# One more bank for the maxima of an attention, one bank less for its projections and rotations

## What was changed

ring1 and pair become one tensor of four banks. The maxima use three of them in turn, and proj, rep and rot use the fourth, named half. Each of these steps is split into two: q and k for proj and rep, the product with the cosine and that with the sine for rot. The second step of each waits until the first has been read. Each half has a slot of its own, so that other steps lie between the halves.

```diff
@@
-        put(b - 40, "proj", it, 0)
-        put(b - 34, "proj", it, 1)
+        for n, slot in enumerate((40, 38.5, 34, 32.5)):
+            put(b - slot, "proj", it, n)
@@
-        put(16 * g - 27, "rep", g)
+        put(16 * g - 28.2, "rep", g, 0)
+        put(16 * g - 27.2, "rep", g, 1)
         put(16 * g - 27, "mask", g)
         for h in range(HG):
             if KIND[g] == 0:
-                put(16 * g - 25 + 4 * h, "rot", g, h)
+                put(16 * g - 26.6 + 4 * h, "rot", g, 2 * h)
+                put(16 * g - 25.2 + 4 * h, "rot", g, 2 * h + 1)
                 put(16 * g - 23 + 4 * h, "rot_split", g, h)
@@
-        ring1 = bank("ring1", [P, 2, T])
+        ring13 = bank("ring13", [P, 4, T])
+        ring1, pair = ring13[:, 0:2, :], ring13[:, 2:4, :]
+        half = ring13[:, 3, :]
         ring2 = bank("ring2", [P, 2, T])
         acc = bank("acc", [P, T])
-        pair = bank("pair", [P, 2, T])
...
@@
                 if what == "proj":
 
                     act.wait_ge(pair_full, PAIR[step] + 1)
-                    act.activation(q_hi[:, n, :], pair[:, 0, :], ACT.Identity, bias=col(C_BQ if n else C_Z))
-                    act.activation(k_hi[:, n, :], pair[:, 1, :], ACT.Identity, bias=col(C_BK if n else C_Z))\
-                        .then_inc(hi_ready, 1)
+                    a = n // 2
+                    if n % 2 == 0:
+                        act.activation(q_hi[:, a, :], half, ACT.Identity, bias=col(C_BQ if a else C_Z)).then_inc(hi_ready, 1)
+                    else:
+                        act.activation(k_hi[:, a, :], half, ACT.Identity, bias=col(C_BK if a else C_Z)).then_inc(hi_ready, 1)
                 elif what == "rep":
                     act.wait_ge(pair_full, PAIR[step] + 1)
                     if g:
                         act.wait_ge(mask_ready, g)
-                    act.activation(qrep[0:96, g % 3, :], pair[0:96, 0, :], ACT.Copy)
-                    act.activation(krep[0:96, :], pair[0:96, 1, :], ACT.Copy).then_inc(pair_free, 1)
+                    if n == 0:
+                        act.activation(qrep[0:96, g % 3, :], half[0:96, :], ACT.Copy).then_inc(pair_free, 1)
+                    else:
+                        act.activation(krep[0:96, :], half[0:96, :], ACT.Copy).then_inc(pair_free, 1)
                 elif what == "prob":
 
                     i = g * 16 + n
@@
 
                     if g == 0 and n == 0:
                         pe.wait_ge(w_loaded, N_LOADS * 16)
-                    normed = hT0 if n else hT1
+                    a, of_k = n // 2, n % 2
+                    normed = hT0 if a else hT1
                     pe.wait_ge(misc_free, MISC["zT", g, 0] + 1)
                     pair_turn(step)
-                    pe.matmul(pair[:, 0, :], w_att[:, 1 - n, 0:P], normed[:, :], start=True, stop=True)
-                    pe.matmul(pair[:, 1, :], w_att[:, 1 - n, P:2 * P], normed[:, :], start=True, stop=True)\
+                    pe.matmul(half, w_att[:, 1 - a, of_k * P:(of_k + 1) * P], normed[:, :], start=True, stop=True)\
                         .then_inc(pair_full, 1)
                 elif what == "v":
                     token_major(step, hT0 if n else hT1, w_att[:, 1 - n, 2 * P:3 * P], P)
                 elif what == "rep":
 
                     pair_turn(step)
-                    pe.wait_ge(pair_free, PAIR["proj", g // GROUPS, KIND[g]] + 1)
+                    pe.wait_ge(pair_free, PAIR["proj", g // GROUPS, 2 * KIND[g] + 1] + 1)
                     gl, a = HEADS_OF[g], KIND[g]
-                    pe.matmul(pair[:, 0, :], strip[:, gl, 0:4, :], q_hi[:, a, :], start=True, stop=False)
-                    pe.matmul(pair[:, 0, :], strip[:, gl, 2:6, :], q_lo[:, a, :], start=False, stop=True)
-                    pe.matmul(pair[:, 1, :], strip[:, gl, 4:8, :], k_hi[:, a, :], start=True, stop=False)
-                    pe.matmul(pair[:, 1, :], strip[:, gl, 5:9, :], k_lo[:, a, :], start=False, stop=True)\
-                        .then_inc(pair_full, 1)
+                    if n == 0:
+                        pe.matmul(half, strip[:, gl, 0:4, :], q_hi[:, a, :], start=True, stop=False)
+                        pe.matmul(half, strip[:, gl, 2:6, :], q_lo[:, a, :], start=False, stop=True).then_inc(pair_full, 1)
+                    else:
+                        pe.matmul(half, strip[:, gl, 4:8, :], k_hi[:, a, :], start=True, stop=False)
+                        pe.matmul(half, strip[:, gl, 5:9, :], k_lo[:, a, :], start=False, stop=True).then_inc(pair_full, 1)
                 elif what == "rot":
 
                     pair_turn(step)
-                    pe.wait_ge(pair_free, PAIR["rep", g, 0] + 1)
+                    pe.wait_ge(pair_free, PAIR["rep", g, 1] + 1)
                     if g == 0:
                         pe.wait_ge(wpu_ready, 1)
-                    head = HEADS_OF[g] * HG + n
-                    q = qrep[0:96, g % 3, :]
-                    pe.matmul(pair[:, 0, :], wpu[0:96, head, 0:P], q, start=True, stop=True)
-                    pe.matmul(pair[:, 1, :], wpu[0:96, head, 64:192], q, start=True, stop=True).then_inc(pair_full, 1)
+                    head, at_half = HEADS_OF[g] * HG + n // 2, 64 * (n % 2)
+                    pe.matmul(half, wpu[0:96, head, at_half:at_half + P], qrep[0:96, g % 3, :], start=True, stop=True)\
+                        .then_inc(pair_full, 1)
                 elif what == "max":
 
                     h, t = n // TT, n % TT
@@
                         pe.wait_ge(mask_ready, g + 1)
                     if rel(g) and t == 0:
                         pe.wait_ge(uhi_ready, rel_count(g) * HG + h + 1)
-                    if r >= 2:
-                        pe.wait_ge(ring1_free, r - 1)
-                    ins = pe.matmul(ring1[:, r % 2, :], qrep[0:96, g % 3, t * P:(t + 1) * P],
+                    if r >= 3:
+                        pe.wait_ge(ring1_free, r - 2)
+                    ins = pe.matmul(ring13[:, r % 3, :], qrep[0:96, g % 3, t * P:(t + 1) * P],
                                     kmask[0:96, HG * (g % 3) + h, :], start=True, stop=not rel(g))
                     if rel(g):
-                        ins = pe.matmul(ring1[:, r % 2, :], u_hi[:, u_of(g), h, t * P:(t + 1) * P],
+                        ins = pe.matmul(ring13[:, r % 3, :], u_hi[:, u_of(g), h, t * P:(t + 1) * P],
                                         pos_hi[:, :], start=False, stop=True)
                     ins.then_inc(ring1_full, 1)
                 elif what == "shift":
@@
                 elif what == "proj":
                     dve.wait_ge(pair_full, PAIR[step] + 1)
                     dve.wait_ge(hi_ready, PROJ[step] + 1)
-                    dve.scalar_tensor_tensor(q_lo[:, n, :], pair[:, 0, :], col(C_BQ if n else C_Z),
-                                             q_hi[:, n, :].bitcast(F32), ALU.add, ALU.subtract)
-                    dve.scalar_tensor_tensor(k_lo[:, n, :], pair[:, 1, :], col(C_BK if n else C_Z),
-                                             k_hi[:, n, :].bitcast(F32), ALU.add, ALU.subtract).then_inc(pair_free, 1)
+                    a = n // 2
+                    if n % 2 == 0:
+                        dve.scalar_tensor_tensor(q_lo[:, a, :], half, col(C_BQ if a else C_Z),
+                                                 q_hi[:, a, :].bitcast(F32), ALU.add, ALU.subtract).then_inc(pair_free, 1)
+                    else:
+                        dve.scalar_tensor_tensor(k_lo[:, a, :], half, col(C_BK if a else C_Z),
+                                                 k_hi[:, a, :].bitcast(F32), ALU.add, ALU.subtract).then_inc(pair_free, 1)
                 elif what == "v":
                     misc_filled(step)
                     v = misc[:, :].rearrange("p (t h d) -> p t h d", t=TT, d=HD)
@@
                                                 ALU.add)
                     ins.then_inc(misc_free, 1)
                 elif what == "rot":
-                    k = rel_count(g) * HG + n
+                    k = rel_count(g) * HG + n // 2
                     dve.wait_ge(pair_full, PAIR[step] + 1)
-                    if k >= 2:
-                        dve.wait_ge(ulo_ready, k - 1)
-                    dve.tensor_tensor(rot_a[:, k % 2, :], pair[:, 0, :], cos_t[:, :], ALU.mult)
-                    dve.tensor_tensor(rot_b[:, k % 2, :], pair[:, 1, :], sin_t[:, :], ALU.mult)\
-                        .then_inc(pair_free, 1)
+                    if n % 2 == 0:
+                        if k >= 2:
+                            dve.wait_ge(ulo_ready, k - 1)
+                        dve.tensor_tensor(rot_a[:, k % 2, :], half, cos_t[:, :], ALU.mult).then_inc(pair_free, 1)
+                    else:
+                        dve.tensor_tensor(rot_b[:, k % 2, :], half, sin_t[:, :], ALU.mult).then_inc(pair_free, 1)
                 elif what == "max":
                     h, t = n // TT, n % TT
                     r = RING1[step]
                     dve.wait_ge(ring1_full, r + 1)
                     if n == 0 and g >= 2:
```

(8 more changed lines are left out.)

## The computation

```python
# plain attention
scores = jnp.einsum('bhqd,bhkd->bhqk', q, k) / np.sqrt(HEAD_DIM)
attn = jax.nn.softmax(scores, axis=-1)
out = jnp.einsum('bhqk,bhkd->bhqd', attn, v)
...
# attention with relative positions
ac = jnp.einsum('bihd,bjhd->bhij', q, k)
bd_full = jnp.einsum('bihd,phd->bhip', q, p)
bd = bd_full[:, :, jnp.arange(Ss)[:, None], rel]
att = jax.nn.softmax((ac + bd) * scale, axis=-1)
```

## Baseline

| what | value |
|---|---|
| median of 3 runs | 2164.27 us (2163.55 to 2166.57) |
| profiled execution: time, span | 2163.03 us, 2161.2 us |
| TensorE busy, share of the span | 1891.8 us, 88% |
| VectorE busy | 1354.2 us, 63% |
| ScalarE busy | 1126.9 us, 52% |
| GpSimd busy | 937.2 us, 43% |
| chain that ended last: TensorE, VectorE, GpSimd | 60%, 15%, 11% |

### One profiled run, no edit

One profiled execution on the slowest core, in us unless ns is written; L12 is line 12 of the kernel. 1 busy time (PEld: TensorE's weight loads), 2 busy tenths in 40 slices (PEclk: granted clock), 3 DMA queues, 4 the chain that ended last, 5 costly groups with the idle time before them and its releaser, 6 DMA issues.

```text
span 2161.2 us, 29142 instructions
## 1 busy us (share of the span) xinstructions
PE 1891.8 (88%) x9518; PEld 1247.9 (58%) x9518; DVE 1354.2 (63%) x2830; ACT 1126.9 (52%) x1956; POOL 937.2 (43%) x1115
## 2 busy tenths in 40 slices
PE   5999899999989998999899989999998594767784
PEld 2665576566656665666576556556664593444453
DVE  5556856685667566656856685667645244788743
ACT  1455555554545555555555555545546242888821
POOL 3332535254424443353435254515532345777324
PEclk9999999999999999999999999999999797888897
DMA  1000000000000000000000000000004674111123
GB/s 47 1 1 6 1 7 12 8 3 8 10 6 3 10 8 6 3 13 11 1 5 13 8 1 8 13 1 3 8 11 117 187 208 114 49 49 49 40 65 109
DMA packets 89711, 66.11 MB, mean 31 GB/s; under 512 B 11405, under 2 KB 81818, under 8 KB 89562
## 3 DMA queue, kind: packets, MB, share of 16 engines
q1 hardware_dynamic: 71866, 39.11, 6.5%
q0 software_dynamic: 10496, 21.58, 3.3%
q10 hardware_dynamic: 7200, 3.54, 0.6%
HBM read 35.67 MB, written 28.53 MB: 30 GB/s over the span
## 4 chain that ended last, share of the span: by engine, by line
PE 60%; DVE 15%; POOL 11%; issue 7%; SPq 3%; ACT 2%; DMA 2%; POOLq 0%; DVEq 0%; ACTq 0%
PE ring L1015 10%; PE acc L1055 10%; PE ring L1038 8%; POOL yg L695 6%; PE ring L1042 5%; PE ring L1043 5%; PE ring L1044 5%; DVE negmax L1483 5%; PE ring L1018 3%; DVE rot_a L1474 2%; DVE rot_b L1475 2%; PE misc L953 2%; SPq L522 2%; POOL xs L702 1%; PE misc L960 1%
## 5 line engine op out<-in xcount | busy, mean ns | idle before, releaser
L1483 DVE TENSOR_REDUCE negmax<-ring 128x1 f32<-128x512 f32 x1024 | 694.5, 688 | 442.6 <-PE ring L1015 248.1
L756 ACT ACTIVATE probs<-ring 128x512 f32<-128x512 f32 x1024 | 603.7, 597 | 608.5 <-PE ring L1044 409.2
L1015 PE MATMUL ring<-kmask,qrep 96*128 96x512 f32 x1024 | 455.7, 445 | 74.3 <-DVE negmax L1483 72.4
L1038 PE MATMUL ring<-qrep,kmask 128*128 128x512 f32 x1024 | 416.5, 407 | 10.6 <-ACT probs L756 8.8
L1015 PEld LDWEIGHTS ring<-kmask,qrep 96*128 96x128 f32 x1024 | 194.0, 189 | 284.0 <-DVE negmax L1483 156.1
L598 POOL TENSOR_TENSOR pool_spare<-neghalf 128x1 f32<-128x1 f32 x64 | 12.3, 192 | 585.0 <-ACT krep L749 582.9
L644 POOL TENSOR_TENSOR rot_a<-rot_a,rot_b 128x512 f32<-128x512 f32 x128 | 163.6, 1278 | 211.8 <-DVE rot_b L1475 211.4
L1055 PE MATMUL acc<-probs,vext 128*9 128x512 f32 x2048 | 250.8, 608 | 0.0
L1038 PEld LDWEIGHTS ring<-qrep,kmask 128*128 128x128 f32 x1024 | 195.2, 191 | 66.7 <-ACT qrep L765 14.8
L649 POOL TENSOR_TENSOR u_lo<-rot_a,u_hi 128x512 fp32r<-128x512 f32 x128 | 165.5, 1293 | 99.1 <-ACT u_hi L761 99.1
L1018 PE MATMUL ring<-pos_hi,u_hi 128*128 128x512 f32 x512 | 204.4, 399 | 0.0
(11 more groups left out here) (308 smaller groups left out, 2760.1 us busy)
## 6 DMA issues: line engine op xcount, KB each, us to landing
ys<-y_tm SPq DMA_DIRECT2D x40, 256.0 KB, 2.7
zin<-xs SPq DMA_DIRECT2D x120, 64.0 KB, 2.1
zin<-xs SPq DMA_DIRECT2D x40, 66.0 KB, 1.9
zin<-xs ACTq DMA_DIRECT2D x40, 64.0 KB, 2.5
xs<-zeros SPq DMA_DIRECT2D x33, 64.0 KB
x_in<-in_x SPq DMA_DIRECT2D x8, 256.0 KB, 2.8
xs<-xk,slots POOLq DMA_INDIRECT x128, 2.3
yg<-ys,slots POOLq DMA_INDIRECT x128, 2.6
```

Source lines behind the costliest of these rows:

```text
L756: act.activation(probs[:, i % NPROB, :], ring2[:, i % 2, :], ACT.Exp, scale=float(HD) ** -0.5).then_inc(ring2_free, 1)
L1015: ins = pe.matmul(ring1[:, r % 2, :], qrep[0:96, g % 3, t * P:(t + 1) * P], kmask[0:96, HG * (g % 3) + h, :], start=True, stop=not rel(g))
L1038: ins = pe.matmul(ring2[:, r % 2, :], kmask[:, HG * (g % 3) + h, at_keys], qrep[:, g % 3, :], start=True, stop=not rel(g))
L1483: dve.tensor_reduce(negmax[:, g % 2, t, h:h + 1], ring1[:, r % 2, :], AX.X, ALU.max, negate=True).then_inc(ring1_free, 1)
```

## A guess before measuring

TensorE was taken to bound the attention, with VectorE mattering only where it holds TensorE up. The terms 36 + 12 - 25 gave 23 us less, so 2141 us, with 2116 to 2163 as the range.

## On the chip

The edit hardly moved the run time (+0.33%).

The kernel became slower: 2173.53 us (2170.08 to 2177.03, 6 runs) against 2165.98 us (2163.55 to 2169.09, 6 runs). The ratio is 1.0033, interval 1.0018 to 1.0047. The profiled execution has a span of 2169.6 us, where the one before had 2161.2. The last matmul of the attention's output starts at 1684.0 us instead of 1674.3, and what follows takes 485.6 us instead of 486.9, so the loss lies in the attention.

The account below looks back on a forecast made before the run.

Parts of the forecast that it names:

- 48 won: Attention: TensorE time expected back, 36 us of short waits before the maxima's matmuls plus 12 us at layer norm and routing.
- 25 lost: Rotations: expected cost in us of the single bank, 0.2 us for each of the 128 rotations.
- TensorE sets the time of the attention, VectorE counts where it holds TensorE up: Attention: TensorE is busy about nine tenths of most slices; VectorE matters only where it holds TensorE up.
- The waits for VectorE's reductions, 72.4 us before the matmuls of the maxima, mostly vanish: Ring of the maxima: TensorE idled 72.4 us before score matmuls; most short waits from rotations and projections should vanish.
- Half of these waits, 36 us, and 12 more at the layer norm would be won by the bank and the split together: Maxima's waits: splitting 1.3 us of VectorE work plus a bank more lead wins 36 us; layer norm and routing 12.
- The single bank costs 0.2 us at each of 128 rotations, 25 us, and nothing elsewhere: Rotations: the second half waits until VectorE has read the first, with about one score tile of lead; 25 us lost.
- no work is added: All engines: matmuls, copies and products keep the same sizes and number.
- The second layer norm and the routing: VectorE is the limit, a third bank shifts it by one reduction: There VectorE is busy 12.52 of 13.50 us; a third bank shifts it by 0.688 us, winning perhaps 12 us.
- The way to the other side: every rotation costs TensorE a reduction of 0.688 us, 2204 us: Rotations: less lead costs 128 times 0.688, 88 us, less 48 won; 2204 us. Chance of over 0.2% slower: 0.12.

## Looking back

### Why the prediction was wrong

I had forecast 2141 us, 23 us less; the kernel became 7.5 us slower. The main cause is the single bank through which projections, repetitions and rotations now go. With the steps split and placed in the same way and two banks for the maxima, the kernel takes 2135.2 us if these steps have two banks in turn, and 2173.1 us if they have one: 38 us. The third bank for the maxima, which is what the single one paid for, gives nothing back: 2173.5 us with it, 2173.1 without. What the change wins is the split, 29 us (2164.2 to 2135.2 us, with new places for the steps but no change in the number of banks). 29 won, 38 lost and 0 for the third bank come to 9 us slower (7.5 in the runs of the two kernels side by side). The forecast had 48 won and 25 lost. Neither error alone turns the sign: with 48 won and 38 lost the kernel would be 10 us faster, with 29 won and 25 lost 4 us faster.

**TensorE sets the time of the attention, VectorE counts where it holds TensorE up.** Right. Between 16 and 1630 us TensorE was busy for 1513.9 us before and 1517.0 us after, VectorE for 1039.8 and 1033.9. The part behind the attention takes 487 us before and 486 after, so all the difference lies in the attention.

**The waits for VectorE's reductions, 72.4 us before the matmuls of the maxima, mostly vanish.** Right as to that wait, wrong as to the time. It fell to 3.3 us. But TensorE's waits in the attention fell only from 92.4 to 86.7 us. 31.0 us went to the second half of a rotation, which waits for the first, and 15.2 to the transposes of the maxima, which need the last reduction of a group however many banks there are. TensorE and VectorE walk through fixed lists. A third bank lets TensorE run one tile further ahead, until it comes to the next step that needs something of a late VectorE. And the waits are not where the loss shows: they are 5.7 us less in sum, while the attention took 9.7 us more and TensorE's busy time in it rose by 12 us, in which late starts and the lower clock are counted.

**Half of these waits, 36 us, and 12 more at the layer norm would be won by the bank and the split together.** This is one of the two steps that failed. The size was too large and its source in part wrong: 29 us were to be had in place of 48, and all of them without a third bank. With the steps split and two banks for the maxima the wait for the reductions went from 72.4 to 39.3 us. 12.9 us of that were seven stops of 1.85 us at the projections, whose two VectorE steps of 0.75 and 0.74 us had stood in a row, and 16.6 us lay near the rotations' products of 0.69 and 0.60 us. No run divides the 29 us between the split and the new places of the steps.

**The single bank costs 0.2 us at each of 128 rotations, 25 us, and nothing elsewhere.** This is the other step that failed, and the one where the loss lies. The rotations were put too high: with turns for the rotations alone the kernel went from 2135.2 to 2146.7 us, 11.5 us, 0.09 us each. The projections and repetitions had no term in the sum, and they cost 26.4 us (to 2173.1). Each group of heads has a repetition of q and one of k, and each round four halves of projections. The k of a repetition waits until ScalarE has copied q: the loads of its weights were held up 48 times in 64, for 20.9 us. The lead-in, the time up to the first maxima, has no other work to hide the turns: these were complete 7.9 us later with one bank than with two (64.2 against 56.3 us). The prediction said rightly that no work is added, and overlooked that each further wait for a turn also stops the load of the next weights, so that the matmul behind it starts late: the mean of the repetition's first k matmul was 395 ns with two banks and 464 with one.

**The second layer norm and the routing: VectorE is the limit, a third bank shifts it by one reduction.** Wrong. The groups of heads there took 32.4 us before and 33.8 after, while the seven others of a round became 1.2 us shorter. VectorE makes a comparison of 1.29 us, a reduction and the first product of a rotation, and TensorE stands for 1.82 us before the second half. Then its granted clock is halved for some microseconds, with matmuls 0.43 us apart instead of 0.24. It was the order that hurt, more than VectorE's work: with the routing's last steps one slot later the changed kernel takes 2154.0 us, 19.5 less, and the kernel before with the same edit only 5 less. But neither such a stop nor the fall of the clock is new, nor due to the single bank alone: the kernel before stood for 1.85 us once a round at the projections, in four of seven rounds with the lower clock behind it, and the kernel with two banks for the split steps stands for 1.68 us at the routing. The clock's part is read from one execution of each kernel: length times (1 - granted clock), summed over the attention, is 8.5 us before and 22.2 us after. The 13.7 us between them are more than the 9.7 us by which the attention became longer. With the halves of a rotation further apart that sum was 1.7 us, but the kernel gained only 11 us, since the last half then stood right before the next repetition and TensorE waited there for 37.9 us. The 38 us between one bank and two for the split steps, both with two banks for the maxima, are another matter. From 50 us on that sum is 11.9 us in either, while the profiled executions are 29.4 us apart, so these are late starts and waits and not the clock. What the third bank did is to win such waits and to lose about as much by the clock (22.2 us in place of 11.9). How much of the first 8 us, up to the first maxima, is clock stays open.

**The way to the other side: every rotation costs TensorE a reduction of 0.688 us, 2204 us.** The side was right, the mechanism only in kind. The rotations' turn costs 0.09 us each, not 0.69; the larger part of the loss came from the steps that I had left out, and the gain that was to outweigh it did not come from the third bank.

### What to carry to other kernels

When a buffer is moved from one ring to another, price both rings by every step that uses them, not only by the most frequent one, and count what has no work around it (here the lead-in). Between engines that walk in fixed order, a longer ring takes away the wait that the profile names, and TensorE then waits at the next step that needs the same late engine; what shortens the whole is to break up the long runs of work on the late engine. Here the steps split and placed anew, with the number of banks left as it was, made the kernel 1.5% faster. And the sum of an engine's waits does not tell whether a change paid: look at its busy time too, in which late starts and a lower clock hide.

### What the runs showed of the hardware that was not expected

- A stop of TensorE can cost more than its idle time. After 1.82 us of idleness the granted clock was 0.57 and 0.58 in the next two stretches of 4 us, with matmuls 0.43 us apart. In both kernels every fall of the clock between 50 and 1630 us (5 before, 10 after) stands beside a stop of 1.37 us or more. It does not follow every time: in the kernel with one bank and two for the maxima TensorE was busy for 2.33 of 4.00 us at the same place (672 to 676 us) and the granted clock of that stretch was 1.00.
- A held-up load of weights is no measure of lost time. 34.3 us of such waits at the rotations came to 11.5 us of the kernel's time.
